# Edge indices loaded sixteen chunks at a time, and nineteen columns of sources fetched row by row instead of fifteen

## What was changed

The indices of sources and targets get one buffer for the whole kernel and come in transfers of 1, 5 and then 16 chunks each, with no wait for a buffer. SyncE fetches 12 columns instead of 10, at 16 rows a chunk instead of 14 and 64 rows instead of 48 ahead of the loop. ScalarE fetches 7 columns instead of 5, at 10 rows a chunk instead of 8, with 32 rows ahead of the loop, and reads its row numbers 16 at a time instead of 8. ScalarE issues its rows before the store, takes the relu of the last chunk ahead of the root and the stores, and has the branch for the usual case second. VectorE makes the hots of a chunk's second stretch one chunk earlier. The number of gathers on GpSimd goes from 701 to 697; TensorE's instructions stay as they were. The last part of the diff, the same move of the hots in the case that these inputs do not take, is left out.

```diff
@@ -16,15 +16,17 @@
 HALF = 4
 W = 96
 SLOTS = 6
+INDEX_CUTS = (0, 1, 6, 22, 38, 54, 70, 86)
 TAKEN = 2
 PAIRS = 33
 PIECES = 3
-ROW_TILES = 10
-ROWS_FIRST = 48
-ROWS_EACH = 14
+ROW_TILES = 12
+ROWS_FIRST = 64
+ROWS_EACH = 16
 ROWS_READ = 16
-ACT_TILES = 5
-ACT_ROWS = 8
+ACT_TILES = 7
+ACT_FIRST = 32
+ACT_EACH = 10
 BATCH = 7
 LN_EPS = 1e-5
 
@@ -88,12 +90,12 @@
 
     act_rowed = []
     for q in range(ACT_TILES):
-        c = P * (q + 1) // ACT_ROWS + 2
+        c = (P * (q + 1) - ACT_FIRST) // ACT_EACH + 2
         while c in pair_of or c in row_tile_of:
             c += 1
         act_rowed.append(c)
     act_tile_of = {t: q for q, t in enumerate(act_rowed)}
-    assert len(act_tile_of) == ACT_TILES and max(act_rowed) < LAST and P % ACT_ROWS == 0
+    assert len(act_tile_of) == ACT_TILES and max(act_rowed) < LAST
 
     def shape_of(t):
 
@@ -105,6 +107,10 @@
             return KL
         return K - TAKEN if t in pair_of else (K - 1 if t in row_tile_of or t in act_tile_of else K)
 
+    def batch_of(t):
+
+        return len(INDEX_CUTS) if t == LAST else sum(1 for low in INDEX_CUTS if low <= t) - 1
+
     def uses(t):
 
         return t // SLOTS + 1
@@ -148,8 +154,8 @@
         def sem(name):
             return ctx.enter_context(nc.semaphore(name))
 
-        src_idx = [sb(f"src_idx{s}", [P, K], I32) for s in range(SLOTS)]
-        dst_idx = [sb(f"dst_idx{s}", [P, K], I32) for s in range(SLOTS)]
+        src_idx = sb("src_idx", [P, CHUNKS, K], I32)
+        dst_idx = sb("dst_idx", [P, CHUNKS, K], I32)
         attr = [sb(f"attr{s}", [P, K, F]) for s in range(SLOTS)]
         x_src = sb("x_src", [P, SLOTS, K, F])
         row_src = [sb(f"row_src{m}", [1, P], I32) for m in range(2)]
@@ -218,8 +224,8 @@
         mlp = node_ps[:, P:P + F]
         col_f = node_ps[:, 2 * P:2 * P + W]
 
-        src_loaded = [sem(f"src_loaded{s}") for s in range(SLOTS)]
-        dst_loaded = [sem(f"dst_loaded{s}") for s in range(SLOTS)]
+        src_loaded = [sem(f"src_loaded{b}") for b in range(len(INDEX_CUTS) + 1)]
+        dst_loaded = [sem(f"dst_loaded{b}") for b in range(len(INDEX_CUTS) + 1)]
         attr_loaded = [sem(f"attr_loaded{s}") for s in range(SLOTS)]
         gathered = [sem(f"gathered{s}") for s in range(SLOTS)]
         last_gathered = sem("last_gathered")
@@ -291,19 +297,20 @@
 
         @block.sync
         def _(sp):
-            def load_src(t):
+            def load_indices(of, to, loaded, b):
+
+                if b < len(INDEX_CUTS):
+                    low, high = (INDEX_CUTS + (FULL,))[b:b + 2]
+                    sp.dma_start(to[:, low:high, :],
+                                 of[low * CHUNK:high * CHUNK].rearrange("(c p k) -> p c k", p=P, k=K)
+                                 ).then_inc(loaded[b], 16)
+                else:
+                    sp.dma_start(to[0:PL, LAST, 0:KL], of[FULL * CHUNK:E].rearrange("(p k) -> p k", k=KL)
+                                 ).then_inc(loaded[b], 16)
+
+            def load_attr(t):
 
                 s, (pc, kc) = t % SLOTS, shape_of(t)
-                sp.dma_start(src_idx[s][0:pc, 0:kc],
-                             src[bass.ds(t * CHUNK, pc * kc)].rearrange("(p k) -> p k", k=kc)
-                             ).then_inc(src_loaded[s], 16)
-
-            def load_rest(t):
-
-                s, (pc, kc) = t % SLOTS, shape_of(t)
-                sp.dma_start(dst_idx[s][0:pc, 0:kc],
-                             dst[bass.ds(t * CHUNK, pc * kc)].rearrange("(p k) -> p k", k=kc)
-                             ).then_inc(dst_loaded[s], 16)
                 sp.dma_start(attr[s][0:pc, 0:kc, :],
                              edge_attr[bass.ds(t * CHUNK, pc * kc), :].rearrange("(p k) f -> p k f", k=kc)
                              ).then_inc(attr_loaded[s], 16)
@@ -336,18 +343,21 @@
                     if p == P - 1 and q + 2 < ROW_TILES:
                         load_row_src(q + 2)
 
-            load_src(0)
+            load_indices(src, src_idx, src_loaded, 0)
             sp.wait_ge(src_loaded[0], 16)
-            load_rest(0)
-            for t in range(1, SLOTS):
-                load_src(t)
-            load_rest(1)
+            load_attr(0)
+            load_indices(dst, dst_idx, dst_loaded, 0)
+            load_indices(src, src_idx, src_loaded, 1)
+            load_indices(dst, dst_idx, dst_loaded, 1)
+            load_attr(1)
             for q in range(2):
                 load_row_src(q)
             for j in range(PARTS):
                 sp.wait_ge(x_loaded[j], 16)
             for t in range(2, SLOTS):
-                load_rest(t)
+                load_attr(t)
+            load_indices(src, src_idx, src_loaded, 2)
+            load_indices(dst, dst_idx, dst_loaded, 2)
             for q in range(ACT_TILES):
                 first = act_rowed[q] * CHUNK + K - 1
                 with nc.allow_non_contiguous_dma(reason="a column of a chunk's sources as one row"):
@@ -357,13 +367,11 @@
             load_rows(0, ROWS_FIRST)
             for t in range(SLOTS, CHUNKS):
                 u = t - SLOTS
-                sp.wait_ge(gathered[t % SLOTS], gathered_by(u))
-                if u in pair_of:
-                    sp.wait_ge(side_taken, pair_of[u] + 1)
-                load_src(t)
                 sp.wait_ge(turned, 2 * u + 2)
-                sp.wait_ge(dst_taken, u + 1)
-                load_rest(t)
+                load_attr(t)
+                if t in INDEX_CUTS:
+                    load_indices(src, src_idx, src_loaded, INDEX_CUTS.index(t) + 1)
+                    load_indices(dst, dst_idx, dst_loaded, INDEX_CUTS.index(t) + 1)
                 load_rows(ROWS_FIRST + u * ROWS_EACH, ROWS_FIRST + u * ROWS_EACH + ROWS_EACH)
             sp.wait_ge(y_ready, TILES)
             sp.dma_start(out[XT * P + SPREAD:N, :], y[XT % 2][SPREAD:XREST, :]).then_inc(end_stored, 16)
@@ -381,12 +389,13 @@
                 s, pc = t % SLOTS, shape_of(t)[0]
                 if t >= SLOTS:
                     pool.wait_ge(added, 2 * (t - SLOTS) + 2)
-                pool.wait_ge(src_loaded[s], 16 * uses(t))
+                if t == 0 or batch_of(t) != batch_of(t - 1):
+                    pool.wait_ge(src_loaded[batch_of(t)], 16)
                 for k in range(pooled(t)):
                     landed = last_gathered if t == LAST and k < HALF else gathered[s]
                     nc.gpsimd.indirect_dma_start(
                         out=x_src[0:pc, s, k, :], out_offset=None, in_=x,
-                        in_offset=bass.IndirectOffsetOnAxis(ap=src_idx[s][0:pc, k:k + 1], axis=0),
+                        in_offset=bass.IndirectOffsetOnAxis(ap=src_idx[0:pc, t, k:k + 1], axis=0),
                     ).then_inc(landed, 16)
 
         @block.scalar
@@ -412,6 +421,24 @@
             act.dma_start(w2_t[F:F + 1, :], b2.rearrange("(a f) -> a f", a=1)).then_inc(bias_loaded[1], 16)
             act.dma_start(b1_col[:], b1.rearrange("(f a) -> f a", a=1)).then_inc(bias_loaded[2], 16)
 
+            rows = []
+
+            def load_rows(low, high):
+
+                for e in range(low, min(high, ACT_TILES * P)):
+                    q, p = e // P, e % P
+                    if p == 0:
+                        act.wait_ge(act_src_loaded[q], 16)
+                        if q >= 2:
+                            act.wait_ge(added, 2 * act_rowed[q - 2] + 2)
+                    if p % ROWS_READ == 0:
+                        _, rows[:] = nc.values_load_multi_w_load_instructions(
+                            act_src[0:1, q, p:p + ROWS_READ], engines=[mybir.EngineType.Activation],
+                            min_val=0, max_val=N - 1,
+                            skip_runtime_bounds_check_because="every source is a row of x")
+                    act.dma_start(x_act[q % 2][p:p + 1, :], x[bass.ds(rows[p % ROWS_READ], 1), :]
+                                  ).then_inc(act_loaded[q % 2], 16)
+
             act.wait_ge(eps_ready, 1)
             for g in range(XGROUPS + 1):
                 act.wait_ge(x_turned, g + 1)
@@ -455,20 +482,6 @@
                 act.wait_ge(y_ready, j + 1)
                 act.dma_start(out[j * P:j * P + n, :], y[m][0:n, :]).then_inc(stored[m], 16)
 
-            def load_rows(t):
-                q, p = t * ACT_ROWS // P, t * ACT_ROWS % P
-                if q < ACT_TILES:
-                    if p == 0:
-                        act.wait_ge(act_src_loaded[q], 16)
-                        if q >= 2:
-                            act.wait_ge(added, 2 * act_rowed[q - 2] + 2)
-                    _, rows = nc.values_load_multi_w_load_instructions(
-                        act_src[0:1, q, p:p + ACT_ROWS], engines=[mybir.EngineType.Activation],
-                        min_val=0, max_val=N - 1, skip_runtime_bounds_check_because="every source is a row of x")
-                    for r in range(ACT_ROWS):
-                        act.dma_start(x_act[q % 2][p + r:p + r + 1, :], x[bass.ds(rows[r], 1), :]
-                                      ).then_inc(act_loaded[q % 2], 16)
-
```

(48 more changed lines are left out.)

## The computation

```python
def reference(x, src, dst, edge_attr, W_edge, b_edge, eps, W1, b1, W2, b2):
    ea = edge_attr @ W_edge.T + b_edge                     # 100000 x 96
    msg = relu(x[src] + ea)                                # gather of 100000 rows of x
    aggr = segment_sum(msg, dst, num_segments=6250)
    h = (1.0 + eps) * x + aggr
    h = relu(h @ W1.T + b1) @ W2.T + b2
    return layernorm(x + h, axis=-1, eps=1e-5)
```

## Where the time went without the edit

| what | value |
|---|---|
| time, median of 3 runs (lowest to highest) | 914.99 us (911.36 to 917.34) |
| time of the profiled execution | 911.93 us |
| its span | 910.0 us |
| TensorE busy | 848.2 us (93%) |
| GpSimd busy | 678.4 us (75%) |
| VectorE busy | 600.6 us (66%) |
| ScalarE busy | 229.5 us (25%) |

### Profiler output for the unedited kernel

The page is one execution under the profiler, slowest core; times in us unless marked ns, Lnnn a source line. Parts: engine busy times, 40 slices in busy tenths (PEclk is TensorE's granted clock), DMA queues, the critical chain, the costliest instruction groups (busy, mean ns, idle before and its releaser), DMA issues.

```text
span 910.0 us, 27255 instructions
## 1 busy us (share of the span) xinstructions
PE 848.2 (93%) x7462; PEld 759.3 (83%) x7462; DVE 600.6 (66%) x2556; ACT 229.5 (25%) x505; POOL 678.4 (75%) x709
## 2 busy tenths in 40 slices
PE   1499999999999999999999999999999999998754
PEld 1388988899888888988988889888998889997753
DVE  6956676766776676767667667676677667675322
ACT  1312222122222222212312122221222222222221
POOL 7777777777777777777777777777777777777772
PEclk9799999999999999999999999999999999999775
DMA  9333333333333343333433333333333343333221
GB/s 215 88 77 93 81 95 90 89 99 82 96 95 81 95 98 82 96 83 94 98 83 96 98 82 95 80 97 99 80 97 86 93 98 81 95 96 81 53 43 21
DMA packets 84916, 81.54 MB, mean 90 GB/s; under 512 B 60918, under 2 KB 60918, under 8 KB 84760
## 3 DMA queue, kind: packets, MB, share of 16 engines
q0 software_dynamic: 22432, 34.46, 18.1%
q1 hardware_dynamic: 47028, 39.73, 15.6%
q10 hardware_dynamic: 15300, 5.56, 2.6%
HBM read 77.28 MB, written 2.40 MB: 88 GB/s over the span
## 4 chain that ended last, share of the span: by engine, by line
PE 77%; POOL 10%; issue 5%; DVE 5%; ACTq 1%; DMA 1%; ACT 0%; DVEq 0%; POOLq 0%
PE side_ps L865 38%; PE ep L843 16%; PE win_ps L875 12%; POOL x_src L387 10%; PE tp L830 8%; PE node_ps L884 1%; PE node_ps L891 1%; ACTq L469 1%; PE win_ps L851 1%; DVE left L561 1%; DVE left L557 1%; DMA x_rows<-in_x 1%; DVE pieces L559 0%; DVE hots L613 0%; DVE pieces L563 0%
## 5 line engine op out<-in xcount | busy, mean ns | idle before, releaser
L387 POOL DMA_INDIRECT x_src<-in_x,src_idx x701 | 677.7, 967 | 214.7 <-issue 210.1
L865 PE MATMUL side_ps<-pieces,hots 128*128 128x288 bf16 (+1 forms) x3234 | 428.0, 287 | 0.3 <-DVE hots L613 0.3
L865 PEld LDWEIGHTS side_ps<-pieces,hots 128*128 128x128 bf16 (+1 forms) x3234 | 316.9, 98 | 74.5 <-DVE hots L613 0.5
L613 DVE TENSOR_SCALAR hots<-side_off 128x256 bf16<-128x256 int16 (+1 forms) x1617 | 257.9, 247 | 26.8 <-PE side_ps L865 24.6
L428 ACT ACTIVATE attr_t<-tp 96x512 f32<-96x512 f32 x196 | 105.5, 587 | 487.1 <-PE tp L830 287.6
L843 PE MATMUL ep<-w_edge_t,attr_t 97*128 97x96 f32 x1564 | 194.3, 278 | 18.6 <-DVE msg L646 17.8
L843 PEld LDWEIGHTS ep<-w_edge_t,attr_t 97*128 97x128 f32 x1564 | 187.1, 195 | 25.6 <-issue 19.3
L875 PE MATMUL win_ps<-onehot,msg 128*96 128x96 f32 x1564 | 155.4, 255 | 2.7 <-ACT msg L437 2.7
L875 PEld LDWEIGHTS win_ps<-onehot,msg 128*96 128x96 f32 x1564 | 150.7, 171 | 5.2 <-ACT msg L437 2.9
L682 DVE TENSOR_TENSOR sums_t<-sums_t,win_ps 96x96 f32 x98 | 24.6, 251 | 192.4 <-PE win_ps L875 188.7
L646 DVE TENSOR_TENSOR msg<-ep,x_src 128x384 f32<-128x384 f32 x196 | 99.1, 539 | 23.9 <-DMA x_src<-in_x,src_idx 19.9
(11 more groups left out here) (61 smaller groups left out, 202.5 us busy)
## 6 DMA issues: line engine op xcount, KB each, us to landing
attr<-in_edge_attr SPq DMA_DIRECT2D x97, 384.0 KB
x_row<-in_x SPq DMA_DIRECT2D x1280, 0.4 KB
x_src<-in_x,src_idx POOLq DMA_INDIRECT x701, 2.4
x_act<-in_x ACTq DMA_DIRECT2D x640, 0.4 KB
x_rows<-in_x ACTq DMA_DIRECT2D x4, 576.0 KB, 9.8
out<-y ACTq DMA_DIRECT2D x48, 48.0 KB
src_idx<-in_src SPq DMA_DIRECT2D x97, 4.0 KB
dst_idx<-in_dst SPq DMA_DIRECT2D x97, 4.0 KB
```

What stands on the lines that cost most here:

```text
L387: nc.gpsimd.indirect_dma_start(out=x_src[0:pc, s, k, :], out_offset=None, in_=x, in_offset=bass.IndirectOffsetOnAxis(ap=src_idx[s][0:pc, k ...
L613: nc.vector.tensor_scalar(hots[0:at, b, :, :], side_off[i % 2][0:at, :, :], float(P * b), None, ALU.is_equal).then_inc(hot_made, 1)
L865: last = nc.tensor.matmul(side_ps[:, c, 0:PIECES * F], hots[0:at, b, c, :], pieces[0:at, b, :, :], start=(b == 0), stop=(b == XT))
```

## Expected

GpSimd's total of gathers was taken to set the end, plus a fixed tail. The sum 915 - 5 (columns) - 2 (tail) - 0.5 (branch) gave 907.5 us; the prediction was 907 us, range 902 to 914.

## Measured

The edit saved 1.5% of the run time.

The kernel after takes 900.70 us (median of 5 runs, 894.14 to 903.96), against 914.99 us before (likewise the median of 5 runs, 911.36 to 917.34). The ratio is 0.9845 with a 95% interval of 0.9818 to 0.9872, a gain of 1.6%. On the chip of the second group of experiments the same two kernels took 891.64 and 911.22 us, ratio 0.9779 (0.9752 to 0.9806). The profiled executions took 911.93 us before and 894.14 after; the latter was the fastest of its five, so the two profiles lie 17.7 us apart and the medians 14.3.

What follows compares the result with a forecast made beforehand.

Steps and rivals of the forecast that it cites:

- Making the hots earlier frees nothing, as TensorE waits for them only 0.3 us in all.: VectorE's hots, made one chunk earlier, were to gain nothing, since TensorE waits for them only 0.3 us in all.
- The columns: Two more columns each on SyncE and ScalarE leave GpSimd 697 gathers: 4 x 1.25 = 5.0 us less.
- The tail: At the end, the last relu, taken ahead of root and store, starts about 2 us earlier.
- The branch: ScalarE's frequent branch now falls through at the end; no row prices that; given 0 to 1 us.
- Neutral, as forecast: All else should be neutral; SyncE's 16 rows, one read and one transfer cost about the same 8.5 us a chunk.
- The feared lag of SyncE or ScalarE behind TensorE: Over 92 chunks either falls 0.15 us a chunk behind, 14 us, partly hidden: about 920 us; slower by over 1%: 0.11.

Runs made afterwards that it cites:

- the second group of experiments: Run on one chip (before: 911.22 us): change with hots put back, 901.46 us; kernel before with joined hots and ScalarE's rows first, 902.62; change again, 891.64.

## Afterwards

### Why the prediction was wrong

The forecast was 907 us, range 902 to 914; the kernel took 900.7. The direction was right, and the gain was nearly twice as large as forecast (14.3 against 8 us), because the largest part, 7.0 us between the two profiles, was not in the sum.

**The main cause: VectorE holds up fewer of GpSimd's gathers.** GpSimd issues some 700 indirect gathers 1.25 us apart, with hardly a wait, and ends last, so each us that it is held is a us of the whole. In the kernel before, 19 of them took 1.2 to 2.3 us instead of 0.94, each beside a back-to-back run of VectorE's one-hot instructions (the hots, bf16 from int16) and each until 0.1 or 0.8 us after that run ended: 11.8 us together. The change makes these hots in one run a chunk instead of two, 89 runs instead of 179, and the held gathers fall to 5 (5.8 us together) in one profile and to none in another. With that order alone put back the kernel took 901.5 us against 891.6 on the same chip, with 21 held gathers; with that order and ScalarE's rows ahead of the store put into the kernel before, and nothing else, it took 902.6 against 911.2. TensorE's clock is no rival: the granted clock from 70 to 800 us is 1.00 in both kernels.

By what means VectorE holds a gather no run here shows. The Trainium skill, SBUF — State Buffer, section "SBUF: two separate sides", says that VectorE and GpSimd share a port pair as an exclusive lock, and that GpSimd cannot write the descriptors of a DMA while VectorE runs an instruction in a 2-port mode. Its section "A bandwidth-pool intuition that's wrong (but worth ruling out)" puts the end of such a block at the end of VectorE's work plus about 115 ns. In which mode the hots ran, no row here shows. In the nine profiles 73 gathers are held: 54 end 0.11 to 0.14 us after the run, where the trace agrees with that, and 19 end at 0.81 to 0.82 us. An overlap is not enough: in the kernel before 375 gathers overlap a run of hots, and 356 of them are not held.

**The step that failed: "Making the hots earlier frees nothing, as TensorE waits for them only 0.3 us in all."** The wait of TensorE was read rightly, and TensorE gained nothing. But the engine that set the end was GpSimd, and the effect of VectorE's order on GpSimd was never asked: the term was put at nothing, and the gathers' length came out 7.0 us less in all. The trace of the kernel before had the hint: mean gather 967 ns, median 944, which over 701 gathers is 16 us, more than all the terms of the forecast together.

**The columns (5.0 us forecast).** Four more columns fetched row by row were to save four gathers. The price of a gather is right: 1.25 us from start to start in the steady state. GpSimd's total sets the end both before and after, and the last adds wait for gathers in both (before, 3.1 to 4.1 us in four late chunks; the forecast had five, but in the last it is 0.7). With fifteen such columns instead of nineteen the last gather started 3.9 us later, 884.89 against 880.95. By time the worth was 3.6 us, with an uncertainty as large (the change against the change with fifteen columns, on two chips); a difference from 5.0 or from 1 us can't be told.

**The tail (2 us forecast).** The last relu was to start 2 us earlier. From the last gather's start to the issue of the last output it takes 11.61 us before and 8.62 after, 3.0 us less. The second half's relu starts at 883.75, 0.03 us after its add, instead of 2 us behind it, and the sums over the first four columns are by then done, so that only four matmuls follow it instead of twelve; that last point was not in the forecast. It is not always so: in the change's second profile twelve follow, and the stretch is 9.4 us. The five profiles with the relu taken ahead lie at 8.4 to 9.4 us; those without lie at 11.6 to 12.2, and at 21.5 with the hots moved alone. The end alone was not changed in any run.

**The branch (0 to 1 us forecast).** At the end it was 2.7 us by the traces of the two kernels: with the usual case first, the time from the last output's issue to the end is 5.3 to 5.6 us in five kernels, and with the usual case second 2.8 to 3.1 in four. With the branch order alone put back it is 5.6. What the forecast did not see is the start. From ScalarE's last row ahead of the branch to its first copy for TensorE it takes 3.6 us with the usual case second, and 1.0 us with the branch order alone put back. TensorE waits 2.3 us for that copy instead of 0.95, its granted clock from 53 to 58 us is 0.50 (1.2 GHz) instead of 1.00 (2.4 GHz), and it comes to its next transposes at 57.6 us instead of 52.5. So the move shifts some 2.7 us from the end to the start, and gains because TensorE's 5 us there do not reach the gathers. The margin is thin: in the change's second profile the last add waits only 0.6 us for its gather. The times do not show either: with the old order put back the ratio is 0.9812, between the two of the whole change. The Trainium skill, Runtime: NRT & Kernel Launch, section "Instruction fetch mechanics", says that a taken branch out of the window already fetched stops the engine until the target has been fetched. The trace agrees in direction, at the end and at the start; it shows no fetch as such.

**Neutral, as forecast.** The index transfers alone changed nothing (ratio 1.0005). They are what makes room on SyncE: 105 us of waiting for TensorE instead of 5, of which the 16 rows a chunk leave 3.9. The feared lag of SyncE or ScalarE behind TensorE did not come: with 16 rows SyncE kept to 8.6 us a chunk, and TensorE was 100% busy from 100 to 500 us and from 700 to 800.

**The sum.** Between the first two profiles, 17.7 us, it is 5.0 for the count of gathers, 7.0 for their length, 3.0 for the tail and 2.7 for the close (all that follows the last output's issue). In the second measurement the change is worth 19.6 us (911.22 to 891.64). Hots and ScalarE's order alone give 8.6, with an interval of 3 us to either side; the columns by price 5.0, the tail 3.0 and the close 2.7 make 10.7. The sum of 19.3 comes nearer than such an interval allows to expect, so that is in part luck.

**What stays open.** Most runs of hots hold no gather: in the three kernels with two runs a chunk 59 gathers are held beside 537 runs, although 389 of these begin in the window of 0.50 us before to 0.38 us after a gather's start. Nor is the number of runs all of it: in the six kernels with one run a chunk 14 are held beside 534 runs, a quarter as many per run. None of those 14 has a run that began later than 0.17 us before the gather's start, as 37 of the 59 do; why, no run here shows. In the change's second profile a run of 24 lay over three gathers and none was held:

```profile
500.35 3.78 DVE L631 TENSOR_SCALAR hots<-side_off 128x256 bf16<-128x256 int16 x24
500.42 0.97 POOL L396 DMA_INDIRECT x_src<-in_x,src_idx  x1 [0.30 <-issue]
...
501.70 0.94 POOL L396 DMA_INDIRECT x_src<-in_x,src_idx  x1 [0.30 <-issue]
...
502.94 0.94 POOL L396 DMA_INDIRECT x_src<-in_x,src_idx  x1 [0.30 <-issue]
```

So where the run falls against the gather seems to decide, and each execution may draw anew. That may be why the runs of one kernel spread over 2 to 13 us, but with two profiles of the change and one of each other kernel this is not shown. The change's two ratios, 0.9845 and 0.9779, differ beyond their intervals, and the cause is open.

### What to carry to other kernels

When one engine issues back to back all through, look at the spread of its instructions beside their median: mean minus median, times the count, is what is to be had without taking any of them out. Then ask of every other engine not only whom it makes wait by semaphores, but whom it holds up with none; here VectorE's bf16 instructions held up GpSimd's gathers, and two runs a chunk joined into one were worth more than four gathers (9.8 us against 5.0 by price).

An order that is good for one engine may need another's to be changed with it: the hots moved alone cost 23 us, because a store waited for y and ScalarE's rows stood behind the store; with the rows ahead of the store the same move gained 8.6.

Where an engine pays for a branch can be chosen. Ask which of the places lies on the path that sets the end: here about 2.7 us went from the end, which everything waits for, to a start that the gathers did not wait for.

### What was not expected of the hardware

- A gather of GpSimd can be held by VectorE for up to 2.5 us more than its 0.94 us (3.42 us in the change with the old order of the branch), with no semaphore between them, and the profile counts that as GpSimd being busy.
- Held gathers end at one of two distances from the end of VectorE's run: 0.11 to 0.14 us, or 0.81 to 0.82 us. The second kind is seen only in the kernels with two runs of hots a chunk, whose runs are shorter.
- The order of the two arms of one branch on ScalarE was worth 2.7 us at the end of the kernel, and cost 2.6 us at its start.
- The same kernel was 1.6% faster than the one before in one measurement and 2.2% in another.
